# Two weights laid out in DRAM as blocks with 4 KB rows, and the carry columns of a chunked scan copied by ScalarE instead of GpSimd

## The diff under test

In DRAM, W_in and WiT now lie as 32 blocks of 128 rows, one block for each tile that a load fetches; a row holds the 8 x 128 float32 values that one partition receives, 4 KB in one piece. Before, the same partition's data were 8 pieces of 512 bytes, 16 KB apart. The number of loads (32 and 32), their bytes, their order and what they wait for stay, and so do the tiles on the chip. The 112 carry copies leave GpSimd's program, where they stood between the last load of W_out and the first of WiT; ScalarE does each as a Copy activation, that of block c-1 behind the SiLU of block c, and that of the last block of a stage ahead of `decay`.

```diff
-    win_d = din("w_in", [DM, 2 * DI])
+    win_d = din("w_in", [32 * 128, KC * 128])
-    wit_d = din("wi_t", [DM, FF])
+    wit_d = din("wi_t", [32 * 128, KC * 128])
...
             @blk.gpsimd
...
                 for mc in range(MC):
                     for j in range(2):
-                        k, c = 2 * mc + j, DI * j + mc * 128
-                        e.dma_start(out=W_in[:, k * 1024:(k + 1) * 1024].rearrange("p (kc m) -> p kc m", m=128),
-                                    in_=win_v[:, :, c:c + 128]).then_inc(wa_in[mc], 16)
+                        k = 2 * mc + j
+                        e.dma_start(out=W_in[:, k * 1024:(k + 1) * 1024],
+                                    in_=win_d[k * 128:(k + 1) * 128, :]).then_inc(wa_in[mc], 16)
                 for q in range(2):
                     e.dma_start(out=W_out.rearrange("p (kc m) -> p kc m", m=1024)[:, 8 * q:8 * q + 8, :],
                                 in_=wout_v[:, 8 * q:8 * q + 8, :]).then_inc(wout_in, 16)
-                for s in range(NS - 1):
-                    for mc in range(MC):
-                        e.wait_ge(h_done, MC * s + mc + 1)
-                        if s:
-                            e.wait_ge(hc_done, MC * (s - 1) + mc + 1)
-                        e.tensor_copy(hcar[:, mc:mc + 1], hb[(MC * s + mc) % 3][:, T - 1:T]).then_inc(hc_done, 1)
                 for i in range(16):
                     e.wait_ge(xz_mm, 32 * (NS - 1) + 2 * i + 2)
                     for j in range(2):
                         k = 2 * i + j
-                        e.dma_start(out=WiT[:, k * 1024:(k + 1) * 1024].rearrange("p (kc m) -> p kc m", m=128),
-                                    in_=wit_v[:, :, k * 128:(k + 1) * 128]).then_inc(wa_in[i], 16)
+                        e.dma_start(out=WiT[:, k * 1024:(k + 1) * 1024],
+                                    in_=wit_d[k * 128:(k + 1) * 128, :]).then_inc(wa_in[i], 16)
...
             @blk.scalar
...
+                def carry(c):
+
+                    e.wait_ge(h_done, c + 1)
+                    if c >= MC:
+                        e.wait_ge(hc_done, c - MC + 1)
+                    e.activation(hcar[:, c % MC:c % MC + 1], hb[c % 3][:, T - 1:T], AF.Copy).then_inc(hc_done, 1)
+
...
                         e.activation(sz[c % 3][:], bank(XZ[(q + 1) % 3]), AF.Silu).then_inc(xz_done, 1)
                         if s + 1 < NS:
+                            if mc:
+                                carry(c - 1)
                             if mc in TR_AT:
                                 fm(4 * (s + 1) + TR_AT[mc])
                             if mc == WPRO_AT:
                                 bc_raw(s + 1)
                     if s + 1 < NS:
+                        carry(MC * s + MC - 1)
                         decay(s + 1)
```

More of the change, by code:

```diff
@@ L293, in _ @@
                 wtl_v = wintl_d.rearrange("(kc p) m -> p kc m", p=128)
-                win_v = win_d.rearrange("(kc p) m -> p kc m", p=128)
-                wit_v = wit_d.rearrange("(kc p) m -> p kc m", p=128)
                 wot_v = wot_d.rearrange("(fc p) m -> p fc m", p=128)
@@ L877 @@
     wga = np.ascontiguousarray(np.concatenate([Wg, Am.reshape(NE * 4, DM)], 0).T)
-    WiT = np.ascontiguousarray(Wi.T)
+    W_inP = np.ascontiguousarray(W_in.reshape(KC, 128, 2, MC, 128).transpose(3, 2, 1, 0, 4).reshape(32 * 128, KC * 128))
+    WiT = np.ascontiguousarray(Wi.reshape(NF, 128, KC, 128).transpose(0, 3, 2, 1).reshape(32 * 128, KC * 128))
     WoT = np.ascontiguousarray(Wo.T)
@@ L890 @@
     nc = _NC_CACHE[key]
-    shared = dict(w_in=W_in, w_intl=W_inTl, w_xp=W_xp, w_b=W_B, w_c=W_C,
+    shared = dict(w_in=W_inP, w_intl=W_inTl, w_xp=W_xp, w_b=W_B, w_c=W_C,
                   w_out=W_out, dcol=dcol, a_log=A_log, wga=wga, bg=bg,
```

## The program it belongs to

```python
# recurrent layer, D_INNER = 2048, D_STATE = 64
xi, z = split(xn @ W_in)                      # W_in: 1024 x 4096
delta, B_raw, C_raw = split(xi @ W_xp)        # 2048 x 129
B, C = B_raw @ W_B, C_raw @ W_C
a = exp(softplus(delta) * -exp(A_log))        # one decay per token
h[t] = a[t] * h[t-1] + (B * xi)[t]            # scan over the 4096 tokens
s = ((C * h + D * xi) * silu(z)) @ W_out      # 2048 x 1024
# mixture: 4 experts, top 2, shared Wi (4096 x 1024) and Wo, rank-4 additions
hid = relu(xn @ Wi.T + lora_e)
g = silu(sum_e w_e * (hid_e @ Wo.T))
out = x + s * g
```

## Where the time went without the edit

| | us |
|---|---|
| time, median of 3 runs (lowest to highest) | 1874.02 (1868.46 to 1985.41) |
| the profiled execution's own time | 1868.12 |
| its span on the slowest core | 1866.6 |

### One profiled run, no edit

One profiled execution on the slowest core, in us unless ns is written; L12 is line 12 of the kernel. 1 busy time (PEld: TensorE's weight loads), 2 busy tenths in 40 slices (PEclk: granted clock), 3 DMA queues, 4 the chain that ended last, 5 costly groups with the idle time before them and its releaser, 6 DMA issues.

```text
span 1866.6 us, 24715 instructions; the slowest of 8 cores (1858.0 to 1866.6 us)
## 1 busy us (share of the span) xinstructions
PE 1728.5 (93%) x8723; PEld 761.2 (41%) x8896; DVE 942.5 (50%) x1126; ACT 419.6 (22%) x513; POOL 120.9 (6%) x197
## 2 busy tenths in 40 slices
PE   2719999999999999999999999999999999999998
PEld 1304444443434444434344444444444444444443
DVE  2419393939486776758261532624426245162452
ACT  1203233323233332322220211202112112121120
POOL 2231010000000000023100000000000000000000
PEclk9759999999999999999999999999999999999999
DMA  9995212212131312099943012021130210301102
GB/s 180 176 127 130 91 68 91 69 68 69 57 102 49 106 47 72 35 124 132 199 82 124 34 57 102 1 102 57 49 110 1 91 68 11 142 6 68 68 1 91
DMA packets 108680, 151.97 MB, mean 81 GB/s; under 512 B 73872, under 2 KB 74000, under 8 KB 106512
## 3 DMA queue, kind: packets, MB, share of 16 engines
q1 hardware_dynamic: 30240, 115.47, 17.3%
q0 software_dynamic: 78320, 34.92, 16.5%
HBM read 143.33 MB, written 41.94 MB: 99 GB/s over the span
## 4 chain that ended last, share of the span: by engine, by line
PE 80%; issue 10%; DVE 4%; DMA 2%; POOL 2%; ACT 1%; DVEq 0%; SPq 0%; ACTq 0%; POOLq 0%
PE ps L504 24%; PE ps L525 24%; PE ps L425 16%; PE ps L460 10%; PE ps L475 2%; PE ps L436 2%; POOL W_in L310 2%; DVE tb L806 1%; DMA braw<-b_stk 1%; DMA xld<-x 1%; PE ps L367 1%; DVE hb L797 1%; ACT sz L608 1%; DVE ub L813 0%; PE ps L375 0%
## 5 line engine op out<-in xcount | busy, mean ns | idle before, releaser
L425 PE MATMUL ps<-xnT,W_in 128*128 128x512 bf16 x1994 | 474.4, 382 | 3.9 <-issue 1.1
L504 PE MATMUL ps<-xnT,WiT 128*128 128x512 bf16 x1993 | 460.9, 380 | 7.4 <-POOL Bst L333 4.2
L504 PEld LDWEIGHTS ps<-xnT,WiT 128*128 128x128 bf16 x2048 | 191.5, 98 | 246.2 <-issue 32.0
L425 PEld LDWEIGHTS ps<-xnT,W_in 128*128 128x128 bf16 x2048 | 187.7, 98 | 230.2 <-issue 34.1
L525 PE MATMUL ps<-WoTb,hw 128*128 128x512 bf16 x1000 | 224.9, 379 | 1.4 <-issue 0.2
L460 PE MATMUL ps<-W_out,ych 128*128 128x512 bf16 x1003 | 222.2, 379 | 1.1
L847 DVE TENSOR_TENSOR st<-ps,st 128x1024 f32<-128x1024 f32 x32 | 39.2, 1225 | 342.5 <-ACT ps L633 342.5
L630 ACT ACTIVATE u<-ps 128x2048 bf16<-128x2048 f32 x64 | 120.1, 1877 | 386.4 <-PE ps L475 386.4
L834 DVE TENSOR_TENSOR hw<-u,w1r 128x2048 bf16<-128x2048 bf16 x64 | 78.4, 1226 | 207.3 <-ACT u L630 207.3
L838 DVE SCALAR_TENSOR_TENSOR vv<-ps,w2r 128x2048 bf16<-128x2048 f32 x64 | 146.7, 2292 | 40.7 <-PE ps L475 40.7
L525 PEld LDWEIGHTS ps<-WoTb,hw 128*128 128x128 bf16 x1024 | 99.6, 98 | 120.7 <-issue 1.8
(11 more groups left out here) (87 smaller groups left out, 954.4 us busy)
## 6 DMA issues: line engine op xcount, KB each, us to landing
xld<-x SPq DMA_DIRECT2D x60, 512.0 KB, 3.7
xnT<-xnT SPq DMA_DIRECT2D x16, 1024.0 KB, 5.8
s_scr<-ss SPq DMA_DIRECT2D x32, 512.0 KB, 2.6
st<-s_scr SPq DMA_DIRECT2D x32, 512.0 KB, 3.6
xt<-x SPq DMA_DIRECT2D x32, 512.0 KB, 4.5
out<-xt SPq DMA_DIRECT2D x32, 512.0 KB, 2.6
W_in<-w_in POOLq DMA_DIRECT2D x32, 256.0 KB, 13.9
WiT<-wi_t POOLq DMA_DIRECT2D x32, 256.0 KB, 7.8
```

The costliest lines, as they stand in the source:

```text
L425: i = e.matmul(bank(XZ[q % 3]), W_in[:, c:c + 128], x[:, kc * T:(kc + 1) * T], start=(kc == 0), stop=(kc == KC - 1))
L504: i = e.matmul(P[g % 2][:, j * 512:(j + 1) * 512], WiT[:, c:c + 128], x[:, kc * T:(kc + 1) * T], start=(kc == 0), stop=(kc == KC - 1))
```

## Measured

New time over old: 0.9886, so faster.

The change makes the kernel about 1 to 1.6% faster. In the first comparison the ratio of its time to that of the kernel before was 0.9886 (95% interval 0.9844 to 0.9929); in a second one, of the same kernel on another occasion, 0.9842 (0.9814 to 0.9870). The kernel before took 1872.38 and 1869.05 us (medians). The executions of the kernel after in which no core ran at a lower clock took 1839.27, 1837.99 and 1839.21 us; the profiled one took 1856.65 us, because cores 4 and 5 ran a stretch of it at a lower clock. Executions in which a whole die ran at a lower clock occur with both kernels and are left out of the ratios; they are why the plain median of the kernel after, 1926.91 us in the first comparison, says nothing about the change.

What follows compares the result with a forecast made beforehand. TensorE, busy 93% of the span, was taken to bound the kernel, so gains come from its idle stretches, with W_out's arrival the next limit. 1868 - 34 - 4 + 2 = 1832 us, between 1816 and 1850.

Steps and rivals of the forecast that it cites:

- gain of 34 us at the start of the W_out multiplications: End of the first stage: of the 42 us by which TensorE could start earlier, 34 remain because W_out lands at 148 us.
- 4 us at the start of the mixture: Turn to the mixture: TensorE's 4.2 us wait for tiles GpSimd makes from braw shrinks by about 4 us through faster WiT rows.
- 2 us for the carries: Steady stages: ScalarE waits for a scan ahead of the next eviction, charged 2 us in all; TensorE stays full.
- The stall goes, and W_out is the next limit: First stage: TensorE's 39.7 us wait disappears with carries on ScalarE; it reaches the W_out multiplications at about 140 us and needs W_out.
- When W_out lands: First stage: some 17 MB from about 67 us, at about 210 GB/s, take 81 us, so W_out is there at 148 us.
- The 210: DMA rate in GB/s assumed from about 67 us for W_in, W_out, x loads and stores; 220 was read for W_out with x.
- 35.2 us: Load time taken for W_out before the change: issued at 131 us, landed near 166 us.
- The restart of the clock: Start of the W_out multiplications: 2 us subtracted for the restart at half clock, in 182.2 - 40 - 2 = 140 us.
- the starting point of 182.2 us: When the W_out multiplications began before the change, from which 40 us and 2 us were subtracted to reach 140 us.
- The strongest way to a slower kernel: Carries in ScalarE's order delay evictions: 0.5 us for each of 112 costs 56 us against 38 gained, 1886 us; slower had chance 0.02.
- the sum of 36 us of gain: Whole kernel: 34 us at the W_out multiplications and 4 us at the mixture, less 2 us for the carries.

## Looking back

### Why the prediction was too optimistic, though its mechanism was right

The main cause of the measured gain: the new layout lets GpSimd issue all loads of W_in and W_out by 50 us instead of 132 us, and brings them faster (from 80 to 110 us GpSimd's queue moved 124 GB/s instead of 97). Before, the first carry copy stood behind those loads in GpSimd's order, VectorE's fourth scan waited 41.7 us for it and TensorE 39.7 us. With the layout alone the kernel took 1838.6 us (ratio 0.984), the same as with both parts; with the carries alone it took 1860.8 us (ratio 0.9956). The carries on ScalarE are worth nothing once the layout is there.

The forecast was 1832 us, at least 1816 and at most 1850, from a gain of 34 us at the start of the W_out multiplications and 4 us at the start of the mixture, less 2 us for the carries. Executions in which no core had a low clock took 1838 to 1839 us. The first comparison, at a ratio of 0.9886 to 1872.4 us (the median of four executions of the kernel before, one of them 1985.41 us), gives 1851 us, just outside; the two executions behind this ratio, 1856.65 and 1839.27 us, have a mean of 1848.0 us, just inside. Point by point:

- **The stall goes, and W_out is the next limit.** Right. TensorE was forecast to be through with W_in at 140 us and was at 137.3 to 143.4 us (median 139.8). It then waits 8 to 16 us for W_out on each core. With half of W_out left out there is no such wait, and the kernel took 1824.4 us.
- **When W_out lands.** Forecast 148 us, from 17 MB at 210 GB/s counted from 67 us on; the multiplications that wait for it begin at 151.4 to 153.3 us, median 152.5. This is the mis-sized term: 4.5 us. Both of its factors were too high, and it was luck that they nearly cancelled. From 67 us to its start core 6 wrote 15.3 MB at 181 GB/s, and no core wrote at more than 183 GB/s; 15.3 MB at 210 GB/s would have given 140 us, when TensorE gets there, and hardly a wait. The 210 leaned on a single stretch of 10 us with 220 GB/s. In that stretch GpSimd's queue moved 1.20 MB, no more than in the one with 122 GB/s (1.22 MB); the rest was x. What was better in it was only the share of the engines' time that this queue took, 75% against 138%. A smaller slip is that W_out landed near 170 us before, and not at 166: 35.2 us is the median of two loads that took 30.8 and 39.5 us.
- **The restart of the clock.** The sum took off 2 us for the restart at half clock after the old wait and forgot that the new wait has one of its own. TensorE stood 12.4 us on core 6 and came back at half clock: the first 94 matmuls took 22.52 us against 20.88 us. That is 1.6 us.
- **The 4 us at the start of the mixture.** Right in size for the slowest core, wrong as a gain of the kernel. Only two of eight cores had this wait (4.2 and 1.4 us); on the others the gain is none. Both the starting point of 182.2 us and this wait were read from the slowest core alone, and the other cores then set the end. That core, core 6, did fall by 35.9 us (1866.6 to 1830.7 us), as the sum had it, though its errors only cancel there, and in the second profile of the same kernel it took 1836.5 us. A median core's span fell by 26.3 us, the slowest one's by 29.9 us, where the sum had 36.
- **The carries hold up ScalarE.** Charged with 2 us, measured as nothing: a median core took 724.2 and 723.2 us from the first W_out multiplication to the mixture with the carries on ScalarE, 723.7 us with them on GpSimd. A carry is 195 ns. ScalarE waited 30.3 us for scans ahead of 27 of them (from 200 to 850 us, core 6), and its waits for TensorE ahead of the evictions of xi were 94.7 us, against 115.5 us over 650 us of the kernel before: most of the one took the place of the other. The strongest way to a slower kernel, 0.5 us for each of 112 carries, did not happen.
- **A term that the sum did not have.** In the profiled execution of the kernel after, cores 4 and 5 ran at 0.81 to 0.82 of the full clock from 161 to about 322 us, which made their spans some 20 us longer (1851.7 and 1855.1 us against 1830.7 to 1836.7 us) and the execution 1856.65 us. Had it taken the 1839.3 us of the other one, the ratio of the first comparison would have been about 0.984 and not 0.9886, an estimate from the two times. In the second comparison, without such a stretch, the ratio was 0.9842.

Two steps failed. The first is the sum of 36 us of gain, which was added up from the waits of one core: for a median core its 34 us at the start of the W_out multiplications lose 1.1 us (that core began them at 181.1 and not 182.2 us before), 4.5 us for W_out and 1.6 us for the forgotten restart, which leaves 26.8 us, the 4 us at the mixture are not there, and neither are the 2 us for the carries; measured were 26.3 us. The slowest core counts, which gained 29.9 us, so the undisturbed time came 6 to 7 us above the forecast. The second is that the sum put the clock at nothing after the restart: the 160 us at 0.81 to 0.82 on two cores cost one execution some 18 us, all that the upper bound left, and carried the 1851 us of the first comparison out of the range. Why the clock was low stays open.

What stays open as well: how much of the layout's gain is the earlier issue and how much the higher rate was not separated. Nor was it separated whether the rate comes from the length of the pieces (4 KB instead of 512 bytes) or from their place in DRAM (together instead of 2 MB apart), since the layout changed both.

### What to carry to other kernels

A stall that is put down to a small copy on GpSimd can be a stall behind GpSimd's loads: look at what stands ahead of the copy in its program, and at when the engine is done issuing, before moving the copy. Weights that are loaded block by block are best stored in DRAM in the order of the blocks, so that each partition's data are one piece; here 64 loads went from 65,536 packets to 8,192 (64 x 128 rows x 8 pieces, or 1), and with nothing else changed GpSimd's queue from 92 to 124 GB/s. A rate that is read for a forecast has to be of the same mix of loads: look at the bytes of each queue, not at their sum. When a stall goes, work out from bytes and an average rate over the whole stretch what lands next, and take waits from all cores, since the slowest core's own wait is not the gain of the kernel.

### What the runs showed of the hardware

- The pace at which GpSimd issued loads went with their packets. The 32 loads of W_in, of the same bytes, took until 129 us with eight pieces for a row, with 92.9 us of idle time of GpSimd in 17 gaps for which the profile shows no wait; with one piece for a row all 32 went out in 17.5 us.
- Eight pieces cost rate too. From 80 to 110 us on core 6, with the carries on ScalarE in both, GpSimd's queue moved 92 GB/s with 108% of the engines' time in the old layout and 124 GB/s with 79% in the new one. The old pieces were 512 bytes as read and 256 bytes as written. The Trainium skill, "DMA: Bandwidth & Descriptors", section "Specifications", gives 512 bytes as the least transfer at full rate; the trace agrees with it if the written side counts, which no run here decides.
- A granted clock between the two usual levels exists: 0.81 to 0.82 on cores 4 and 5 for some 160 us, with TensorE busy without a gap, while cores 6 and 7 of the same die had 1.00 between 180 and 400 us. The Trainium skill, "TensorE: Matmul & The Clock Gate", section "Part 1: The HAM clock gate (the "warmup" mystery)", states a peak-current limit of 13/16 (0.8125) that takes a whole die. The number agrees. That the whole die is taken does not hold in this execution; it does in one of 2143.9 us of the same kernel, where cores 0 to 3 had mean clocks of 0.813 to 0.816. That it comes whenever all cores are busy does not hold: the cores' clocks are on record for 31 executions in the comparisons, and in 19 of them every core had 0.979 or more.
